# Group 0 in two halves of 16 batch rows, weights from ScalarE's queue, context's matmuls ahead of the last outer product

## The edit

Group 0 is gathered, spread, fetched, multiplied and taken through the first layer as two halves of 16 batch rows. The first half stands ahead of the first slot; the second half's transposes (H), products and matmuls (I) and output (J) stand inside group 0's body, at the slots that `h` in FIRST gives. Four of the twelve spreads of each half, and the loads of the weights w0 and w1 (w1 in two parts), are issued from ScalarE's queue. Only group 0 and group 1 are gathered ahead of the bodies; the bodies 0, 1 and 2 have lists of their own for GpSimd, which gather two and three groups ahead. The first four bodies stand outside the loop instead of two. In the tail, three of the context's matmuls stand ahead of the last outer product and the fourth right behind it; the fourth of the second layer's sums stands behind the third layer's loop instead. The core of the diff:

```diff
+HB = GB // 2
+HC = GC // 2
+EQ, EF = 8, 5
...
-FIRST = dict(MIDDLE, m=[9 + 3.2 * c for c in range(NCH)], q=[0.1 * c for c in range(NCH)],
-             g=[13, 15, 17, 19, 23, 25, 27, 29, 33, 34], p=[35 + 0.5 * c for c in range(NCH)])
+              n=[4.5, 14.5, 24.5, 34.5], g=[(3 + 1.5 * i, i, 3) for i in range(QF)],
+              p=[(20 + 2.2 * c, c, 2) for c in range(NCH)], r=[12.5, 22.5, 32.5, 42.5], kinds=KINDS, h=None)
+FIRST = dict(MIDDLE, m=[21.6 + 1.5 * c for c in range(NCH)], x1=(32, 33),
+             h=dict(e=3.5, e_act=4.5, p=[3.3 + 1.1 * c for c in range(NCH)], m=[5.2 + 1.2 * c for c in range(NCH)],
+                    x1=(13.2, 14.2)),
+             g=[(7 + 0.5 * i, i, 2) for i in range(6)] + [(13 + 0.5 * i, 6 + i, 2) for i in range(4)],
+             p=[(16 + c, c, 1) for c in range(2)] + [(23 + c, 2 + c, 1) for c in range(5)]
+             + [(33 + c, c, 2) for c in range(NCH)])
+SECOND = dict(MIDDLE, g=[(3 + 0.5 * i, i, 2) for i in range(QF)] + [(13 + i, i, 3) for i in range(2)]
+              + [(23 + i, 2 + i, 3) for i in range(3)], p=[(33 + c, c, 2) for c in range(NCH)])
+THIRD = dict(MIDDLE, g=[(3 + i, 5 + i, 2) for i in range(5)] + [(8 + 1.2 * i, i, 3) for i in range(QF)])
...
+            sp.dma_start(ids_h_sb[:, :, :].rearrange("p h i -> p (h i)"), ids_h).then_inc(s_ids_h, 16)
+            sp.dma_start(first_h_sb[:, :], first_h).then_inc(s_ids_h, 16)
             sp.dma_start(ids_sb[:, :], ids).then_inc(s_ids, 16)
...
-            sp.dma_start(w0a_raw, w0a).then_inc(s_w0, 16)
-            sp.dma_start(w0b_raw, w0b).then_inc(s_w0, 16)
-            sp.dma_start(w1_raw, w1).then_inc(s_w1, 16)
...
+            def spread_half(h):
+
+                for q in range(EQ):
+                    sp.dma_start(half_rows(h, 19 + q * EF, EF),
+                                 rows[q * HB:(q + 1) * HB, 0, h * EF:(h + 1) * EF, :]).then_inc(s_xt_h[h], 16)
+
+            def fetch_half(h):
+                cols = slice(h * HC, (h + 1) * HC)
+
+                def rows_at(base, step):
+                    return bass.AP(xt.tensor, h * HC + base * B * D, [[B * D, NF], [step * B * D, NSH], [1, HC]])
+
+                sp.dma_start(emb_t[0:NF, 0, cols],
+                             bass.AP(xt.tensor, h * HC + 19 * B * D, [[B * D, NF], [1, HC]])).then_inc(s_embt_h[h], 16)
+                sp.dma_start(xa[0:PP, 0, cols], rows_at(19, 0)).then_inc(s_ab_h[h][0], 16)
+                for c in range(NCH):
+                    sp.dma_start(xb[0:PP, 0, c, cols], rows_at(XBASE[c], 1)).then_inc(s_ab_h[h][c], 16)
...
+            for h in range(2):
+                sp.wait_ge(s_rows_h[h], 16 * EF)
+                spread_half(h)
+                sp.wait_ge(s_zero, 1)
+                sp.wait_ge(s_xt_h[h], 12 * 16)
+                fetch_half(h)
+            sp.wait_ge(s_embs, 1)
...
+            def transposes_half(h):
+                pe.wait_ge(s_embt_h[h], 16)
+                if h:
+                    pe.wait_ge(s_embs_h, 1)
+                for t in range(2 * h, 2 * h + 2):
+                    last = nc.tensor.transpose(y[YB - 1][:, t * NJ:(t + 1) * NJ], emb_t[0:NJ, 0, t * P:(t + 1) * P],
+                                               ident[0:NJ, 0:NJ])
+                last.then_inc(s_unit if h else s_unit_h, 1)
+
+            def first_layer_half(h, c):
+                cols = slice(h * HC, (h + 1) * HC)
+                ps = ps_x1[:, cols] if h else y[0][:, cols]
+                pe.wait_ge(s_prod_first, h * NCH + c + 1)
+                nc.tensor.matmul(ps, w0s[0:PP, c, :], xb[0:PP, 0, c, cols], start=(c == 0),
+                                 stop=(c == NCH - 1)).then_inc(s_l0 if h else s_l0_h, 1)
...
             pe.wait_ge(s_const, 7 * 16)
             pe.wait_ge(s_w0sum, 1)
 
-            pe.wait_ge(s_w1hi, 6)
+            pe.wait_ge(s_w1hi, 5)
             for i in range(5):
-                nc.tensor.matmul(y[i], ident[:, :], w1_raw[:, 0:512], start=True, stop=True)
-            transposes(0, 0, y[YB - 1])
+                nc.tensor.matmul(y[1 + i], ident[:, :], w1_raw[:, 0:512], start=True, stop=True)
+            transposes_half(0)
             for c in range(NCH):
-                first_layer(0, 0, c)
-            pe.wait_ge(s_embs, 1)
-            body(0, 0)
...
+            for m in range(3):
+                top1(m, None, ctx_sb[:, :])
             free_after(NG - 1, TAIL + 3)
             outer_product(NG - 1, 1, TG - 1, last_outer)
-            for m in range(3):
-                top1(m, None, ctx_sb[:, :])
+            top1(3, None, ctx_sb[:, :])
...
-            top1(3, None, ctx_sb[:, :])
+            top1(3, 1, outer[:, NF, :])
...
+            half = 20 * H
+            act.dma_start(w1_raw[:, 0:half], w1[:, 0:half]).then_inc(s_w1[0], 16)
+            act.dma_start(w1_raw[:, half:], w1[:, half:]).then_inc(s_w1[1], 16)
+            act.dma_start(w0a_raw, w0a).then_inc(s_w0, 16)
+            act.dma_start(w0b_raw, w0b).then_inc(s_w0, 16)
...
+                act.wait_ge(s_rows_h[h], 16 * EF)
+                for q in range(4, EQ):
+                    n = EF if q < EQ - 1 else EF - 1
+                    act.dma_start(half_rows(h, (q - 4) * EF, n),
+                                  rows[q * HB:(q + 1) * HB, 0, h * EF:h * EF + n, :]).then_inc(s_xt_h[h], 16)
+                if h == 0:
+                    fields_half(0)
+                    x1_half(0)
...
-            dve.wait_ge(s_w0, 32)
-            nc.vector.tensor_tensor(w0s_f, w0a_raw, w0b_raw, ALU.add).then_inc(s_w0sum, 1)
             for k in range(NS):
                 dve.wait_ge(s_w1hi, k + 1)
                 c = slice(k * 512, k * 512 + len(fields_of(k)) * H)
                 nc.vector.tensor_tensor(w_lo[:, c], w1_raw[:, c], w_hi[:, c].bitcast(F32),
                                         ALU.subtract).then_inc(s_w1lo, 1)
+            dve.wait_ge(s_w0, 32)
+            nc.vector.tensor_tensor(w0s_f, w0a_raw, w0b_raw, ALU.add).then_inc(s_w0sum, 1)
             for c in range(NCH):
-                dve.wait_ge(s_ab[0][c], 32 if c == 0 else 16)
-                product(nc.vector, 0, c).then_inc(s_prod_first, 1)
-            x1_low(0, 0)
-            body(0, 0)
-            body(1, 1)
-            with dve.Fori(0, 5) as pair:
-                body(pair * 2 + 2, 0)
-                body(pair * 2 + 3, 1)
+                product_half(0, c)
+            x1_low_half(0)
...
+            pool.wait_ge(s_ids_h, 32)
+            for h in range(2):
+                nc.gpsimd.tensor_tensor(idx_h[:, h, :], ids_h_sb[:, h, :], first_h_sb[:, :],
+                                        ALU.add).then_inc(s_idx_h, 1)
+                pool.wait_ge(s_idx_h, h + 1)
+                pool.sem_inc(s_pool_passed)
+                for i in range(EF):
+                    nc.gpsimd.indirect_dma_start(
+                        out=rows[:, 0, h * EF + i, :], out_offset=None, in_=table,
+                        in_offset=bass.IndirectOffsetOnAxis(ap=idx_h[:, h, i:i + 1], axis=0)
+                    ).then_inc(s_rows_h[h], 16)
             pool.wait_ge(s_ids, 32)
-            for g in range(3):
-                for i in range(QF):
-                    gather(g, g % 2, i)
+            for i in range(QF):
+                gather(1, 1, i)
```

More of the change, by code:

```diff
@@ L72, in chain_order @@
     steps = [(at["x1"][1], ("X", 0, 0))]
+    if at["h"]:
+        steps += [(x, ("I", c, 0)) for c, x in enumerate(at["h"]["p"])] + [(at["h"]["x1"][1], ("J", 0, 0))]
     for t in range(TG):
@@ L83, in pe_order @@
     steps += [(m, ("M", c, 0)) for c, m in enumerate(at["m"])]
+    if at["h"]:
+        steps += [(at["h"]["e"], ("H", 0, 0))] + [(m, ("I", c, 0)) for c, m in enumerate(at["h"]["m"])]
     return steps + [(s, ("O", t, 0)) for t, s in enumerate(at["o"])]
@@ L90, in act_order @@
     steps += [(at["e"] + 0.5, ("E", 0, 0)), (at["x1"][0], ("X", 0, 0))]
+    if at["h"]:
+        steps += [(at["h"]["e_act"], ("H", 0, 0)), (at["h"]["x1"][0], ("J", 0, 0))]
     return steps + [(s + O_ACT, ("O", t, 0)) for t, s in enumerate(at["o"])]
 def pool_order(at):
-    return [(x, (kind.upper(), i, 0)) for kind in "gpqr" for i, x in enumerate(at[kind])]
+    steps = [(x, ("G", i, ahead)) for x, i, ahead in at["g"]] + [(x, ("P", c, ahead)) for x, c, ahead in at["p"]]
+    return steps + [(x, ("R", t, 0)) for t, x in enumerate(at["r"])]
 def in_bodies(order):
@@ L107, in sort @@
         return [(mine, what) for x, mine, what in sorted(steps)]
-    return {"first": sort(own(FIRST) + late(MIDDLE)), "middle": sort(own(MIDDLE) + late(MIDDLE)),
+    return {"first": sort(own(FIRST) + late(MIDDLE)), "second": sort(own(SECOND) + late(MIDDLE)),
+            "third": sort(own(THIRD) + late(MIDDLE)), "middle": sort(own(MIDDLE) + late(MIDDLE)),
             "last": sort([(x, True, what) for x, what in order(LAST)] + late(MIDDLE))}
@@ L123 @@
 POOL_ORDER = in_bodies(pool_order)
+POOL_BODY = {0: "first", 1: "second", 2: "third", NG - 1: "last"}
 BANKED = {kind: [(what, own) for own, what in steps if what[0] in "LOEN"]
```

(107 more changed lines are left out.)

94 lines of the change are left out of this document (67 added, 27 removed).

## What the kernel has to compute

```python
def _cin_layer(X0, Xi, W, b):
    Wr = W.reshape(H, F0_, Fi)
    return jnp.einsum('hjk,bjd,bkd->bhd', Wr, X0, Xi) + b[None, :, None]
e = jnp.stack([tbl_0[ids[:, 0]], ..., tbl_38[ids[:, 38]]], axis=1)   # 512 x 39 x 16
X0 = e
for W, b in [(W0, b0), (W1, b1), (W2, b2)]:
    Xi = _cin_layer(X0, Xi, W, b)
    res.append(Xi.sum(axis=2))
h = jnp.concatenate([z, dense_ctx], axis=1)        # z: the three sums, 512 x 384
h = jnp.maximum(h @ W_top1 + b_top1, 0.0)
h = jnp.maximum(h @ W_top2 + b_top2, 0.0)
y = h @ W_top3
```

## Where the time went without the edit

| what | value |
|---|---|
| time, median of 3 runs | 673.31 us (672.57 to 674.13) |
| the profiled execution's own time, and its span | 672.52 us, 670.7 us |
| TensorE matmul busy | 638.6 us (95%) |
| VectorE busy | 545.9 us (81%) |
| ScalarE busy | 483.7 us (72%) |
| GpSimd busy | 404.0 us (60%) |
| mean granted TensorE clock | 0.992 |

### Its profile

How to read it: one execution, slowest core, us unless ns; L and a number is a source line. 1 busy time by engine, 2 the same in 40 slices (tenths; PEclk the granted TensorE clock), 3 DMA queues, 4 the chain that set the end, 5 groups by cost and what they waited for, 6 DMA issues and landing times.

```text
span 670.7 us, 11748 instructions
## 1 busy us (share of the span) xinstructions
PE 638.6 (95%) x2502; PEld 459.0 (68%) x2502; DVE 545.9 (81%) x1357; ACT 483.7 (72%) x1695; POOL 404.0 (60%) x490
## 2 busy tenths in 40 slices
PE   0599999999999999999999999999999999998998
PEld 0257777777777777777777777777777777663563
DVE  2568989898888889898989898988888898996441
ACT  0356878787878787777878787878787877886341
POOL 6788877767768594958585858677673611114120
PEclk9999999999999999999999999999999999998899
DMA  7565232213141404040403122231313001500000
GB/s 215 122 154 127 54 92 74 64 35 104 18 118 14 123 11 124 8 128 6 122 12 98 37 69 67 45 90 30 108 18 116 6 1 24 218 1 0 0 1 0
DMA packets 66834, 44.52 MB, mean 66 GB/s; under 512 B 47457, under 2 KB 50401, under 8 KB 66546
## 3 DMA queue, kind: packets, MB, share of 16 engines
q1 hardware_dynamic: 61682, 42.85, 22.1%
q0 software_dynamic: 5120, 1.32, 2.7%
HBM read 40.89 MB, written 1.94 MB: 64 GB/s over the span
## 4 chain that ended last, share of the span: by engine, by line
PE 55%; issue 20%; POOL 20%; SPq 2%; DMA 1%; DVE 1%; ACT 0%; POOLq 0%; DVEq 0%
PE y L482 12%; PE y L483 12%; PE y L484 12%; PE ps_x L469 8%; POOL rows L787 7%; POOL xb L682 6%; PE y L490 3%; POOL halves L801 3%; POOL fold L805 2%; PE y L556 2%; POOL x L810 2%; PE y L537 2%; PE y L577 1%; PE y L566 1%; PE y L567 1%
## 5 line engine op out<-in xcount | busy, mean ns | idle before, releaser
L623 ACT ACTIVATE y<-y,embs 128x128 f32<-128x128 f32 x1286 | 351.6, 354 | 69.8 <-PE y L484 68.0
L482 PE MATMUL y<-w_hi,x_hi 128*128 128x512 f32 (+1 forms) x640 | 301.5, 471 | 2.7 <-issue 1.6
L716 DVE SCALAR_TENSOR_TENSOR acc<-y,embs,acc 128x128 f32<-128x128 f32 x954 | 270.2, 344 | 15.8 <-PE y L484 0.5
L725 DVE TENSOR_TENSOR acc<-y,acc 128x512 f32<-128x512 f32 x322 | 221.9, 690 | 48.1 <-ACT y L623 32.9
L483 PE MATMUL y<-w_lo,x_hi 128*128 128x512 f32 (+1 forms) x640 | 247.6, 387 | 0.0
L484 PE MATMUL y<-w_hi,x_lo 128*128 128x512 f32 (+1 forms) x640 | 246.5, 385 | 0.0
L787 POOL DMA_INDIRECT rows<-in_table,idx x160 | 153.8, 961 | 55.7 <-issue 40.7
L482 PEld LDWEIGHTS y<-w_hi,x_hi 128*128 128x128 f32 x640 | 120.2, 188 | 56.0 <-issue 11.3
L483 PEld LDWEIGHTS y<-w_lo,x_hi 128*128 128x128 f32 x640 | 120.5, 188 | 44.1 <-issue 21.9
L801 POOL TENSOR_TENSOR halves<-acc 128x256 f32<-128x256 f32 x64 | 47.3, 739 | 148.2 <-DVE acc L716 135.0
L484 PEld LDWEIGHTS y<-w_hi,x_lo 128*128 128x128 f32 x640 | 120.2, 188 | 23.9
(11 more groups left out here) (59 smaller groups left out, 225.8 us busy)
## 6 DMA issues: line engine op xcount, KB each, us to landing
xb<-xt SPq DMA_DIRECT2D x112, 234.0 KB
xa<-xt SPq DMA_DIRECT2D x16, 234.0 KB
rows<-in_table,idx POOLq DMA_INDIRECT x160
outer<-in_w SPq DMA_DIRECT2D x1, 2496.0 KB, 13.1
xb<-in_w SPq DMA_DIRECT2D x1, 2496.0 KB, 9.9
embd<-embs SPq DMA_DIRECT2D x128, 10.0 KB, 1.8
xt<-rows SPq DMA_DIRECT2D x80, 20.0 KB, 1.6
emb_t<-xt SPq DMA_DIRECT2D x16, 78.0 KB
```

Of the source, the lines that this page charges most:

```text
L482: nc.tensor.matmul(o[:, 0:n], hi, w_hi[:, c], start=True, stop=False)
L623: last = nc.scalar.mul(to[:, c], ps[:, c], embs[:, par, t, f:f + 1])
L716: nc.vector.scalar_tensor_tensor(out=a[:, c], in0=ps[:, c], scalar=embs[:, par, t, f:f + 1], in1=a[:, c], op0=ALU.mult, op1=ALU.add).then_ ...
L725: nc.vector.tensor_tensor(a[:, 0:n], ps[:, 0:n], a[:, 0:n], ALU.add).then_inc(s_chain, 1)
```

## A guess before measuring

The prediction took TensorE to bound the kernel once running, with only the start and tail changed: 673.3 - 1.5 (start) - 6.3 (tail) = 665.5 us, range 660.5 to 670.5.

## Timing with the edit

Run time went up by 1.4%.

The changed kernel took 682.46 us as the median of 4 runs (681.51 to 685.02), beside 673.72 us (672.57 to 675.07) for the kernel before on the same chip: a ratio of 1.0145, with a 95% interval of 1.0118 to 1.0172. It is slower by about 9.8 us by the ratio, and by 8.7 between the medians.

A forecast was written before the change was run, and what follows sets the result against it.

The forecast's parts named there:

- The first slot near 31 us: At the start, the first slot was expected near 31 us instead of 39.44, some 8 us earlier.
- five gathers fewer: At the start, five gathers fewer ahead of the first spread may let it begin 6.3 us earlier, near 13.6.
- the doubled spreads: At the start, 12 spread issues instead of 6, four behind ScalarE's casts, lose about 3 us again.
- behind the fetch: At the start, the half fetch carries half the bytes, so 4 us instead of 8 pass from it to the first slot.
- Most of that is given back ... leave about 1.5 us: In group 0, a stall, first-layer work and VectorE's extra products leave about 1.5 of the start's 8 us gain.
- a wait of 3 us for the second half's data: Near slot 3.5, TensorE reaches the transposes near 34 us, data arrives from about 37 to 43: stall about 3 us.
- 2 for its first layer: In group 0, about 2 us of first-layer work for the second half moves behind the start.
- The rival that was named: Clock drop in group 0, and GpSimd's three groups' gathers delay group 1: start loses about 10 us, time near 677; slower 0.09.
- The tail: 6.3 us expected: At the tail, filled idle time and less half clock gain 7.5 us at most, taken as 6.3 for partial success.
- three context matmuls: At the tail, three context matmuls at 0.86 us each, 2.58 us, fill TensorE's 2.45 us wait for the last x2.
- the half clock: At the tail, if the clock stays up after the filled gap, 10.3 us at half clock shrink by 5.1.
- 7.5 at most: Upper limit of the tail's gain: the filled gap and the shrunken half-clock stretch together.

## Afterwards

### Why the prediction was wrong

The forecast was 665.5 us, within 660.5 to 670.5, and the kernel took 682.46. The tail was read rightly in the main and the start wrongly: it was to gain 1.5 us, and from group 4 on the kernel is 16.0 us behind.

**The main cause.** Halving group 0 put the data of the groups behind it late. SyncE's queue has to spread and fetch group 0 twice (34 transfers instead of 15) before it reaches group 1, so that group 1's fetch of xb began at 56.4 us instead of 39.7, while TensorE's list asks for group 1's first layer at about 57. TensorE idled 5.07 us there and then ran at half clock. With group 1's first layer moved later in TensorE's list alone, that idle time was gone, group 1 started 4.6 us earlier and the kernel took 677.40 us, about 5 us less. GpSimd's gathers, three groups ahead in the kernel before, lost that lead too: group 4's fetch began at 142.6 us instead of 112.2, and TensorE waited in body 2, the stretch of group 2's slots. With group 4 gathered one body earlier, that body's loss in the trace fell from 5.6 to 1.5 us. With both edits, and a third at the start (the weights held until the indices had landed, which left the first slot where it was), group 4 started 5.7 us behind the kernel before instead of 16.0, and the time was 673.22 us. In sum, by the traces of the kernel before and the changed one: 4.6 us gained at the first slot, 14.3 lost in group 0, 0.6 in group 1, 5.6 in group 2, 0.1 behind it, and 5.8 gained in the tail, which is 10.2 us of span.

**"The first slot near 31 us".** It came at 34.88. The prediction's own terms give 32.1 us (39.44 less 6.3, plus 3, less 4). The term that failed is the first, five gathers fewer taken as 6.3 us saved: the first spread began at 17.85 us instead of 19.89, which is 2.0. The gathers did get shorter, with 8.9 us from the addition of the indices to the first spread instead of 16.7. But the indices themselves landed some 6 us later, and GpSimd's addition began at 9.00 us instead of 3.19, since the weights, nearly all of the 3.51 MB that the profile's page counts on ScalarE's queue, were issued in the same microseconds. The DMA share was 0.79 in the first 10 us against 0.49 before. The Trainium skill, "DMA: Bandwidth & Descriptors", section "Issuing engines are not separate DMA queues", says that transfers from all engines run on the same 16 DMA engines and interleave; the trace agrees. The other two terms were nearer: the doubled spreads cost about 1 us instead of 3, and 4.5 us instead of 4 lay behind the fetch. What the late indices cost by themselves stays open: in the run of the three edits, where the weights waited for the indices, the half's first product came 2.8 us earlier, but TensorE's matmuls on the weights began 3.0 us later, and the first slot came at 35.23 us.

**"Most of that is given back ... leave about 1.5 us".** The prediction let group 0 lose about 6.5 of the 8 us: a wait of 3 us for the second half's data, 2 for its first layer, and VectorE's extra products. Group 0 lost 14.3. The wait for the second half's data was sized about rightly: over the first ten slots TensorE idled 0.8 us and lost 1.7 to half clock, and where the clock stayed full there (in the run with group 5's gathers spread out and in that of the three edits) it idled 2.5 to 2.6 us instead; these ten slots took 12.5 to 12.8 us either way, against 7.4 before. The second half's seven matmuls cost 3.3 us instead of 2, if they take in the slots what 14 such passes took in a row (3.29 us). The step that failed is the path: the prediction followed the second half's own data and never SyncE's queue further, to group 1. There 5.07 us of idle time and 1.7 us lost to half clock, 6.8 us together, stood at nothing in its sum, and so did the 6.2 us that groups 1 and 2 lost. Of group 0's 14.3 us, some 1.7 stay unassigned. Even with TensorE's long wait taken out, group 0 lost 9.3 to 9.6 us, about twice what the earlier first slot had gained.

**The rival that was named.** The prediction's slower case had a clock drop in group 0 and GpSimd making group 1 wait, for a loss of about 10 us at the start, and gave it 0.09. The start lost 16. The clock did drop, and group 1 did wait, though for data behind SyncE's queue and not for GpSimd's gathers. Those came due two groups later, and there too through late data: spreading group 5's gathers out made the kernel slower, 686.35 us, with GpSimd idle 5.17 us for group 4's data.

**The tail: 6.3 us expected.** The changed kernel's trace shows 5.8. By itself on the kernel before, the new order gave 3.9 us (ratio 0.9941, 0.9918 to 0.9964). The mechanism was right: three context matmuls, 2.76 us where 2.58 were estimated, filled the 2.45 us of idle time. The mis-sized term is the half clock, which was mostly to vanish: it lasted 3.4 us in the changed kernel's trace and about 7 in that of the new order alone. In two other traces of the same tail there was none, and the tail was 7.5 us shorter than before, which is the "7.5 at most" of the prediction.

**What stays open.** Gathering group 4 earlier, alone, returned 4.8 us by group 3 in the trace and 3.2 at the end of the profiled run, since the tail ran 1.6 us longer at half clock. In the median of its four runs nothing of that is left (1.0144 times the kernel before, and the changed kernel 1.0145 times), and the other three have no trace. Why the clock was half from 35 to 38 us is not known either: of the five traces with that start, three show it and two do not.

### What to carry to other kernels

Before a first stage is split so that it starts sooner, follow the queue that feeds it to the end of the list: here two halves cost SyncE's queue more than twice the issues, and the next group's data paid for it. A software pipeline's lead is worth more than its first microseconds; look up, for each later consumer, when its transfer is issued and when an in-order engine will ask for it. Lay the two traces on each other at fixed points of the work: this shows at once in which group the time was lost, and that the steady part is the same. Where an edit moves two chains at once, as holding the weights back did, it can't tell which of them had been the limit.

### What the runs showed of the hardware

TensorE's clock fell to half in the tail without idle time before it. In the changed kernel the windows show 0.55 and 0.60 from 632 to 636 us, with TensorE busy throughout; what it had done just before were the context's matmuls, of 16 rows instead of 128, and the last outer product. After 5.07 us of idle time in group 0 the clock was half as well. The Trainium skill, "TensorE: Matmul & The Clock Gate", Part 1, has the clock follow how busy TensorE has been lately; group 0's stall agrees with that. The tail does not show it, since the engine was never idle there by the trace, and the length of the stretch differed between traces of the same tail, from none (with the embd transfers on ScalarE's queue, and with group 5's gathers spread) to about 7 us (the new order of the tail alone).

Issuing transfers from ScalarE's queue is not free for ScalarE: eight issues of 10 KB kept it from its other work for 5.77 us, in the middle of the slots, with 5.91 us of idle time in its rows.

A small transfer can be held up for long beside large ones from another queue: the second index load, 2.5 KB on SyncE's queue, took 7.7 us from issue to landing while the weights were loaded from ScalarE's, and 2.0 us where the weights waited for the indices.
